# Scores per head in row tiles of 32, and a gated attention state in 32x32 tiles

### What does this kernel compute?

```python
# x, ctx: (32, 256, 256); DH = 32 features per head, 8 heads
q = _layernorm(x); k = v = ctx
cs = cumsum(log_sigmoid(fgate))                     # per head
log_D = where(tril, cs[i] - cs[j] + igate[j], -inf)
D = exp(log_D - max_j log_D)
C = (q @ k.T / sqrt(DH)) * D                        # per head, 256 x 256
normalizer = maximum(abs(sum_j C), exp(-max_log_D))
h = (C / (normalizer + EPS)) @ v
x = x + tanh(g_xattn) * multihead_layernorm(h, outnorm_weight)
z = _layernorm(x)                                   # int8 rows, scale by absmax
x = x + tanh(g_ffn) * (int8(z) @ int8(rhs)) * scales
```

### What does the change do?

The zero-padded query blocks and their copies go. Each head's scores are a matmul over the head's own 32 rows of keys and queries, two heads in turn from two row groups into two banks. All three groups of blocks of two heads per half of the features lie side by side in a bank, 384 columns of it, and VectorE multiplies 768 columns at once, two times per sample, in place of 512 three times. The state is made and used in 32x32 tiles, one for each head. The decay of the queries, before a product over rows on GpSimd followed by transposes on TensorE, is spread over the partitions by a matmul with a constant (`head_pick`) and multiplied into the transposed queries on VectorE. The state is copied out by ScalarE. `z_scale` is computed from tiles of another layout. The order of the calls in the steps of ScalarE, VectorE and TensorE changes. The diff is cut to its core.

```diff
+ROWS = 3
...
-BLOCKS = 3
+PAIRS = 2
...
-        q_blk = sb("q_blk", [P, BLOCKS, HPG, HG * T * P])
...
-        d_sb = sb("d_sb", [P, GROUPS, NH, HALF])
-        c_sb = sb("c_sb", [P, GROUPS, NH, HALF])
+        d_sb = sb("d_sb", [P, HPG, GROUPS, HG, HALF])
+        c_sb = sb("c_sb", [P, HPG, GROUPS, HG, HALF])
         k_dec = sb("k_dec", [P, E])
-        q_dec = sb("q_dec", [P, E])
         q_decT = sb("q_decT", [P, HG, P])
-        state = sb("state", [P, HG, P])
+        state = sb("state", [P, HG, DH])
         u_sb = sb("u_sb", [P, 4, P])
...
-        z_amax = sb("z_amax", [P, T])
-        z_scale = sb("z_scale", [P, 2, T])
+        z_amax = sb("z_amax", [P, 3, 6])
+        z_scale = sb("z_scale", [P, 2, 5, 4])
...
-        decay = sb("decay", [G, 2, P])
-        decay_col = sb("decay_col", [P, 2, 2, QUAD, NH])
+        decay = sb("decay", [G, 2, 2, P])
+        head_pick = sb("head_pick", [G, QUAD, HG, P])
+        decay_col = sb("decay_col", [P, 2, QUAD, NH])
...
-        arg_ps = pb("arg_ps", [P, NH, HALF])
-        qk_ps = [pb("qk_ps0", [P, NH, HALF]), pb("qk_ps1", [P, NH, HALF])]
+        arg_ps = pb("arg_ps", [P, HPG, HG, HALF])
+        qk_ps = pb("qk_ps", [P, PAIRS, 512])
...
+        qk_blocks = qk_ps[:, :, 0:GROUPS * HG * HALF].rearrange("p h (i n j) -> p h i n j", i=GROUPS, n=HG)
...
-            def q_blocks(b):
-
-                if b.exists():
-                    if b.n == 0:
-                        sp.wait_ge(preset, 4)
-                    sp.wait_ge(qT_kept, b.count())
-                    wait(sp, qk_made[HIGH1], b + -BLOCKS)
-                    for h in range(HPG):
-                        rows = slice(DH * h, DH * (h + 1))
-                        sp.dma_start(q_blk[rows, b.n % BLOCKS, h],
-                                     qT[rows, b.n % LONG].rearrange("p g t i -> p (g t i)"))\
-                          .then_inc(blk_loaded[b.n % BLOCKS], 16)
-
...
-            def decayed_q(b):
-
-                if b.exists():
-                    pool.wait_ge(q_rows_done, b.count())
-                    pool.wait_ge(decay_col_kept, quad_of(b).count())
-                    wait(pool, state_made, b + -1)
-                    pool.tensor_tensor(
-                        q_dec[:, :].rearrange("p (h d) -> p h d", d=DH),
-                        q_row[:, b.n % LONG, 1].rearrange("p (h d) -> p h d", d=DH),
-                        decay_col[:, quad_of(b).n % 2, 0, b.n % QUAD].unsqueeze(2).to_broadcast([P, NH, DH]),
-                        ALU.mult).then_inc(q_dec_done, 1)
 
...
             def exponentials(b, i):
                 if b.exists():
                     act.wait_ge(arg_made[i], b.count())
-                    wait(act, c_done[i], b + -1)
-                    act.activation(d_sb[:, i], arg_ps[:, :, :], ACT.Exp).then_inc(exp_done[i], 1)
-
-            def keep_q_decT(b):
-                if b.exists():
-                    act.wait_ge(state_made, b.count())
+                    wait(act, c_done[1], b + -1)
+                    act.activation(d_sb[:, :, i].rearrange("p h n j -> p h (n j)"),
+                                   arg_ps[:, :, :, :].rearrange("p h n j -> p h (n j)"), ACT.Exp).then_inc(exp_done[i], 1)
+
+            def keep_state(b):
+                if b.exists():
+                    act.wait_ge(q_decT_kept, b.count())
                     wait(act, cv_made, b + -1)
-                    act.activation(q_decT[:, :, :].rearrange("p g i -> p (g i)"),
-                                   misc[0][:, HG * P:2 * HG * P], ACT.Copy).then_inc(q_decT_kept, 1)
+                    act.activation(state[:, :, :].rearrange("p g d -> p (g d)"), misc[0][:, 0:HG * DH],
+                                   ACT.Copy).then_inc(state_kept, 1)
 
...
-                    act.activation(decay[:, 0], a_m[:, S + P:2 * S], ACT.Exp, bias=a_m[:, S + P - 1:S + P],
-                                   scale=-1.0)
-                    act.activation(decay[:, 1], a_m[:, 0:P], ACT.Exp, bias=neg_mid[:, :])\
+                    wait(act, state_made, b + -(QUAD + 1))
+                    act.activation(decay[:, quad_of(b).n % 2, 0], a_m[:, S + P:2 * S], ACT.Exp,
+                                   bias=a_m[:, S + P - 1:S + P], scale=-1.0)
+                    act.activation(decay[:, quad_of(b).n % 2, 1], a_m[:, 0:P], ACT.Exp, bias=neg_mid[:, :])\
...
             def step(k):
                 gate_log(k + 3)
-                exponentials(k + -1, HIGH1)
                 z_rows(k + -3)
                 keep_qT(k + 8)
                 q_rows(k + 9)
                 keep_u(k + -1)
+                exponentials(k, LOW)
                 keep_cs(k + 3)
-                keep_q_decT(k)
                 keep_pre(k + 4)
                 keep_a(k + 3)
+                keep_state(k)
+                exponentials(k, HIGH0)
                 round_rows(k + -3)
                 squares(k + -1)
-                exponentials(k, LOW)
+                exponentials(k, HIGH1)
                 keep_gates(k + 4)
                 norm_floor(k + 1)
                 neg_m127(k + 2)
                 norm_squared(k + -1)
-                exponentials(k, HIGH0)
                 decays(k + 2)
...
-            def product(b, i):
-
-                if b.exists():
-                    dve.wait_ge(exp_done[i], b.count())
-                    dve.wait_ge(qk_made[i], b.count())
+            def product(b, half):
+
+                if b.exists():
+                    dve.wait_ge(exp_done[HIGH1], b.count())
+                    dve.wait_ge(qk_made[half], b.count())
                     wait(dve, cv_made, b + -1)
-                    dve.tensor_tensor(c_sb[:, i], d_sb[:, i], qk_ps[(b.n + i) % 2][:, :, :], ALU.mult)\
-                       .then_inc(c_done[i], 1)
-
-            def keep_state(b):
-
-                if b.exists():
-                    dve.wait_ge(q_decT_kept, b.count())
+                    heads = slice(PAIRS * half, PAIRS * (half + 1))
+                    dve.tensor_tensor(c_sb[:, heads].rearrange("p h i n j -> p h (i n j)"),
+                                      d_sb[:, heads].rearrange("p h i n j -> p h (i n j)"),
+                                      qk_ps[:, :, 0:GROUPS * HG * HALF], ALU.mult).then_inc(c_done[half], 1)
+
+            def decayed_q(b):
+
+                if b.exists():
+                    dve.wait_ge(state_made, b.count())
                     wait(dve, cv_made, b + -1)
-                    dve.tensor_tensor(state[:, :, :], misc[0][:, 0:HG * P].rearrange("p (g n) -> p g n", g=HG),
-                                      head_block, ALU.mult).then_inc(state_kept, 1)
+                    dve.tensor_tensor(q_decT[:, :, :], misc[0][:, HG * DH:HG * DH + HG * P].rearrange("p (g i) -> p g i", g=HG),
+                                      qT[:, b.n % LONG, :, 1], ALU.mult).then_inc(q_decT_kept, 1)
 
...
-                    dve.tensor_scalar(z_scale[:, b.n % 2], z_amax[:, :], SCALE_MIN, 1.0 / INT8_MAX,
+                    dve.tensor_scalar(z_scale[:, b.n % 2, :, 0:3], z_amax[:, :, 0:5], SCALE_MIN, 1.0 / INT8_MAX,
...
             def step(k):
                 log_forget(k + 3)
-                product(k + -1, HIGH1)
+                product(k + -1, 1)
                 z_absmax(k + -3)
                 z_scale_of(k + -3)
                 z_inverse(k + -3)
                 x_stats(k + 10)
                 linear(k + -4)
                 negative_a(k + 3)
+                decayed_q(k)
                 scan_m_tile(k + 3)
-                keep_state(k)
                 scan_m_low(k + 3)
                 r_stats(k + -2)
                 r_moments(k + -2)
                 norm_both(k + -1)
                 sum_squares(k + -1)
                 gate_abs(k + 4)
-                product(k, LOW)
                 head_variance(k + -1)
-                product(k, HIGH0)
+                product(k, 0)
                 both_shifts(norms_of_x(k + 10))
...
+                    def columns(quarter):
+                        return arg_rhs[:, parity, heads, quarter].rearrange("k (n h) j -> k h n j", n=HG)
+
...
-            def scores(b, i):
-
-                if b.exists():
-                    if i == LOW:
+            def scores(b, half):
+
+                if b.exists():
+                    if half == 0:
+                        pe.wait_ge(qT_kept, b.count())
                         wait_dma(pe, k_loaded, b)
-                        wait_dma(pe, blk_loaded, b, copies=HPG)
-                    if i < 2:
-                        wait(pe, c_done[i + 1], b + -1)
+                        wait(pe, c_done[1], b + -1)
                     else:
-                        pe.wait_ge(c_done[i - 2], b.count())
-                    bank = qk_ps[(b.n + i) % 2]
+                        pe.wait_ge(c_done[0], b.count())
                     for n in range(HG):
-                        heads = slice(n * HPG, (n + 1) * HPG)
-
-                        def block(keys, t, i0):
-                            c = (n * T + t) * P + i0
```

(118 more changed lines are left out.)

35 lines of the change are left out of this document (17 added, 18 removed).

### Where does the old version spend its time?

One profiled execution on the slowest core, in us unless ns is written; L12 is line 12 of the kernel. 1 busy time (PEld: TensorE's weight loads), 2 busy tenths in 40 slices (PEclk: granted clock), 3 DMA queues, 4 the chain that ended last, 5 costly groups with the idle time before them and its releaser, 6 DMA issues.

```text
span 412.1 us, 12191 instructions
## 1 busy us (share of the span) xinstructions
PE 328.7 (80%) x4044; PEld 242.5 (59%) x4044; DVE 306.3 (74%) x886; ACT 280.9 (68%) x723; POOL 245.9 (60%) x264
## 2 busy tenths in 40 slices
PE   0364389898789879888989889888988898999921
PEld 0233257676567667666767667666766665777710
DVE  1423627787799679977799779967888679998972
ACT  1755246796688678867788668767856666878761
POOL 7003222874687647955588467855677568976563
PEclk9999999999999999999799989998989999999965
DMA  5676765441444555455425644444434331433202
GB/s 175 186 205 198 227 216 153 131 135 46 138 134 157 159 159 157 128 164 157 123 65 168 177 136 146 157 134 132 133 93 114 110 103 44 108 101 106 79 26 76
DMA packets 53550, 55.19 MB, mean 134 GB/s; under 512 B 9896, under 2 KB 44940, under 8 KB 53260
## 3 DMA queue, kind: packets, MB, share of 16 engines
q1 hardware_dynamic: 53488, 54.42, 44.3%
HBM read 36.63 MB, written 8.39 MB: 109 GB/s over the span
## 4 chain that ended last, share of the span: by engine, by line
PE 31%; DVE 27%; issue 17%; ACT 8%; DMA 5%; POOL 4%; DVEq 1%; POOLq 0%; ACTq 0%
PE qk_ps L1112 7%; DMA x_in<-x 5%; PE ub_ps L1178 4%; PE misc L1214 4%; DVE z_amax L970 3%; DVE lin L993 3%; PE u_ps L1138 3%; DVE z_scale L976 3%; DVE c_sb L829 3%; PE misc L1162 3%; ACT z L575 3%; DVE f_st L784 2%; DVE h_var L952 2%; DVE ss L943 2%; DVE r_st L811 2%
## 5 line engine op out<-in xcount | busy, mean ns | idle before, releaser
L1112 PE MATMUL qk_ps<-q_blk,kT 128*128 128x256 f32 (+1 forms) x512 | 101.6, 389 | 0.7 <-DVE c_sb L829 0.7
L1112 PEld LDWEIGHTS qk_ps<-q_blk,kT 128*128 128x128 f32 (+1 forms) x512 | 66.9, 168 | 16.6 <-DVE c_sb L829 3.2
L480 POOL TENSOR_TENSOR y<-y,w_head 128x512 f32<-128x512 f32 x32 | 40.9, 1279 | 54.6 <-DVE y L961 54.6
L829 DVE TENSOR_TENSOR c_sb<-d_sb,qk_ps 128x512 f32<-128x512 f32 x96 | 65.1, 679 | 3.9 <-ACT d_sb L549 2.9
L549 ACT ACTIVATE d_sb<-arg_ps 128x512 f32<-128x512 f32 x96 | 56.7, 591 | 5.0 <-PE arg_ps L1092 3.0
L1138 PE MATMUL u_ps<-c_sb,v_row 64*32 64x64 f32 (+1 forms) x2048 | 48.7, 225 | 1.6 <-DVE c_sb L829 1.6
L1073 PE MATMUL misc<-consts,q_row 128*128 128x128 f32 x128 | 24.0, 320 | 30.0 <-ACT q_row L565 20.1
L409 POOL TENSOR_TENSOR q_dec<-q_row,decay_col 128x256 f32<-128x256 f32 x32 | 19.7, 617 | 46.2 <-PE misc L1165 42.8
L1138 PEld LDWEIGHTS u_ps<-c_sb,v_row 64*32 64x32 f32 (+1 forms) x2048 | 34.5, 108 | 14.6 <-DVE c_sb L829 1.8
L488 POOL TENSOR_TENSOR res<-res,y 128x512 f32<-128x512 f32 x32 | 40.8, 1275 | 2.5
L401 POOL TENSOR_TENSOR res<-res,lin 128x512 f32<-128x512 f32 x32 | 40.7, 1271 | 2.2 <-DVE lin L993 2.2
(11 more groups left out here) (114 smaller groups left out, 724.8 us busy)
## 6 DMA issues: line engine op xcount, KB each, us to landing
x_in<-x SPq DMA_DIRECT2D x32, 256.0 KB, 3.4
kT<-ctx_T SPq DMA_DIRECT2D x32, 256.0 KB, 3.6
c_in<-ctx SPq DMA_DIRECT2D x32, 256.0 KB, 4.5
q_blk<-qT SPq DMA_DIRECT2D x128, 64.0 KB, 2.9
res<-x SPq DMA_DIRECT2D x32, 256.0 KB, 3.1
out<-res SPq DMA_DIRECT2D x32, 256.0 KB, 2.2
arg_rhs<-c_rhs SPq DMA_DIRECT2D x2, 912.0 KB
arg_rhs<-parts SPq DMA_DIRECT2D x48, 8.0 KB, 2.1
```

Source lines behind the costliest of these rows:

```text
L480: pool.tensor_tensor(y_rows, y_rows, w_head[:, :].unsqueeze(1).to_broadcast([P, T, E]), ALU.mult).then_inc(y_weighted, 1)
L829: dve.tensor_tensor(c_sb[:, i], d_sb[:, i], qk_ps[(b.n + i) % 2][:, :, :], ALU.mult)\
L1112: return pe.matmul(bank[keys, heads], kT[:, b.n % KSLOTS, n, t, keys], q_blk[:, b.n % BLOCKS, :, c:c + HALF], start=True, stop=True)
```

### How fast was the old version?

| | before |
|---|---|
| median of 3 runs | 419.67 us |
| the profiled execution's own time | 414.46 us |
| its span in the profile | 412.1 us |
| PE busy (matmul) | 328.7 us, 80% |
| PEld busy (weight load) | 242.5 us, 59% |
| DVE busy (VectorE) | 306.3 us, 74% |
| ACT busy (ScalarE) | 280.9 us, 68% |
| POOL busy (GpSimd) | 245.9 us, 60% |
| DMA moved | 55.19 MB, 134 GB/s |
| mean granted TensorE clock | 0.959 |

### What happened to the run time?

Change in run time: +55.9%.

The changed kernel takes 649.02 us (median of 4 runs, 645.79 to 653.17), against 418.69 us for the kernel before on the same chip. The ratio is 1.559, with an interval from 1.551 to 1.567: 230 us slower. The profiled execution took 653.17 us.

What follows compares the result with a forecast made beforehand. TensorE was taken to bound the kernel; 0.8 us saved on scores and 0.25 us on existing waits, less 0.7 us new idle, gave 0.35 us a step, 11 us over 32 steps: 409 us, range 388 to 442 us.

Steps and rivals of the forecast that it cites:

- the strongest case for a slower kernel: Scores on TensorE: weight loads of 128 columns do not overlap between row groups, scores over 4 us a step, about 455 us.
- the new wait: TensorE before the second half of the scores, which needs both banks and the whole first product: 0.7 us of new idle.
- The scores: TensorE's score matmuls: 1.5 to 2.9 us a step, say 2.3, against 3.1 before, if row groups overlap; 0.8 us saved.
- The product of 768 columns: VectorE's product over 768 elements: about 950 ns each, from 409 ns for 256 and 678 ns for 512.
- `z_scale`: VectorE's z_scale operation: perhaps 0.35 us of its 541 ns saved.
- The state groups: TensorE's state products and the spread decay: come out even, with eight small matmuls for two large ones.
- The existing waits of TensorE at its other groups: Less work on VectorE, GpSimd and the DMA queue shortens these TensorE waits by some 0.25 us a step.

### Why was the prediction wrong?

The forecast was 409 us, with 388 to 442 us as the range, from a sum of 0.35 us gained in each of 32 steps. The kernel took 649 us.

**The main cause is TensorE's granted clock.** It fell from 0.96 to 0.62 of full speed, because much of TensorE's time now goes to matmuls that use 32 of the array's 128 rows. The sum took every duration from rows near full clock and had no term for a change of the clock. This was the step that failed, and neither the range nor the strongest case for a slower kernel (455 us) had it. The runs that show it:

- When the kernel before reads 32 rows instead of 128 in its score matmuls, with nothing else changed, its clock falls from 0.92 to 0.75 and its time rises from 421 to 494 us.
- When nine matmuls a step over the whole array, whose output is thrown away, are added to the changed kernel, its clock rises from 0.62 to 0.90 and its time falls from 649 to 561 us.
- When the same nine read only 32 rows, the clock is 0.60 to 0.64 and the time 725 us.

An engine's busy share says nothing of this: TensorE is busy 80% of the span at clock 0.96 before, 87% at 0.62 in the changed kernel, 86% at 0.90 with the nine whole-array matmuls and 92% at 0.60 with the nine 32-row ones.

How much work the change took off the array can be counted from the shapes. In columns of the full array (records times moving columns times the share of rows and of columns in use), the scores of a sample were 8 x 256 + 8 x 256 / 2 = 3072 and are now 32 x 64 / 4 + 32 x 64 / 8 = 768. Counted by rows alone it is a quarter as well. The two state groups went from 1024 to 256, but only by their columns; by rows alone they stayed the same. The runs above vary the rows, so the effect of the rows is shown and that of the columns is not.

The Trainium skill (TensorE: Matmul & The Clock Gate, What's actually happening) says that the throttled state is the default and that recent activity of the engine releases it, by how busy the engine has been. The two levels agree with this trace. Its busy time alone does not: a TensorE that is busy 92% of the time was granted 0.60, one that is busy 86% was granted 0.90.

**Where the clock falls.** In the changed kernel's profile the clock falls 21 times between 60 and 610 us. Each time TensorE is somewhere between the start of the first and the end of the second half of the scores, some 5 us of a 12.8 us step, which hold the 32-row matmuls, the z transposes and the wait for the product. So the new wait takes part in the cause, as it lies between the thin scores. With five whole-array matmuls a step in this one place the clock rose to 0.84 and the time fell to 548 us.

**How the 230 us divide.** At full clock a step of the changed kernel takes about 12.8 us. This is read off one step of a kernel whose scores read 64 rows (12.8 us, and its score groups last as long as with 32 rows), and off one with nine added matmuls, less the time that they add. Both of these steps hold 1.0 us for the cumulative sums of one quad, and none of the 2.3 us for its gates; each comes once in four steps, which brings the average to 12.6 us. With five added matmuls a step, four steps in a row at full clock take 13.7 us each, about 12.9 without the 0.8 us that the added ones cost. The kernel before took 10.8 us a step, the changed one takes 18.0 us. So about 2 us a step or 64 us come from the new structure, and 5.2 us a step or 166 us from the clock; together 230 us. This division is an estimate, as no run had the changed structure at full clock throughout.

**The scores: the term was mis-sized.** They were put at 2.3 us a step, with a highest value of 2.9, against 3.1 before. At full clock they take two times 1.73 us, 3.5 us. The 3.1 us before was read too high as well: it is three times the length of a group, and the groups overlap with what follows. From start to start they take 1.05, 0.86 and 0.87 us, 2.8 us in all; two of them in TensorE's timeline of the kernel before:

```profile
208.64 1.03 PE L1112 MATMUL qk_ps<-q_blk,kT 128*64 128x256 f32 x8
209.69 0.39 PE L1092 MATMUL arg_ps<-arg_rhs,arg_lhs 114*128 114x512 bf16 x1
209.92 1.03 PE L1112 MATMUL qk_ps<-q_blk,kT 128*128 128x256 f32 x4
210.78 0.39 PE L1189 MATMUL misc<-ident_b,z_q 128*128 128x128 bf16 x4
```

So the gain of 0.8 us was a loss of 0.7 us. That the two row groups would run side by side was right: the records of the two row groups start 6 to 7 ns apart, and with 128 rows, where they can't, a half takes 2.75 us instead of 1.73. What was missed is that a pair of records with 128 weight columns still takes 112 ns for only 64 moving columns, and that each change between 64 and 128 columns leaves 0.15 to 0.20 us between two starts, four times in a half with the one behind it.

The Trainium skill (TensorE: Matmul & The Clock Gate, LDWEIGHTS (loading the stationary operand)) says that a weight load lasts as long as its columns need, whatever its rows, and gives P / 1.2 ns, 107 ns for 128 columns. The trace agrees at full clock: such loads start every 108 to 112 ns, a pair of 32-row ones as well as a single one of 128 rows. At the low clock the pairs start every 213 ns, so there the measurement decides.

**The new wait: named, but undersized.** It was put at 0.7 us. In the full-clock stretches of the changed kernel TensorE idles 1.1 to 2.0 us there, since VectorE does not start the product at once: in the kernel with nine added matmuls a small operation on 128x16 elements (`h_var`), of 1.28 us, stands in front of it. Over the whole span the idle time is 34.0 us, 1.1 us a step.

**What was not in the sum.** The weighted values and the state product between them take 2.9 us a step at full clock (252.32 to 255.20 us in the kernel with nine added matmuls), against 2.0 before. Two things are seen in the single starts there. The halves interleave with the blocks, so the shape of the tile changes seven times instead of four, each with a gap of 0.15 to 0.20 us between starts. And as long as only two heads have their product, only two column groups are in use: two records start in every 56 ns, where before four did. An order of two heads at a time in the kernel before, which came to the other two after four matmuls and kept four records in every 56 ns, cost only 0.6% (0.1 to 1.0%); turns as long as the changed kernel's were not tried by themselves.

**What was right.** The product of 768 columns takes 951 ns, as was put. The products cost VectorE 60.9 us, 4.2 less than before, and `z_scale` fell from 541 to 169 ns. The state groups come out nearly even at full clock, as was put: the product with the state takes 0.57 us in place of 0.54, and making the state with the decay 0.9 us in place of 0.8. With the state over the whole array the changed kernel took 703 us, not less. The existing waits of TensorE at its other groups did shorten, and by more than the 0.25 us that were put: in the four full-clock steps with five added matmuls they come to 0.3 us a step, before to 1.1. What of this is due to the relief of the other engines and what to TensorE's longer step, no run separates.

**Open.** The state over the whole array gave more columns of the array work and yet a lower clock (0.577, one execution). With 64-row scores and four heads in turn on top it was 0.615, where the 64-row scores alone gave 0.727. So neither the rows nor rows times columns, summed over a step, order all these kernels. That all falls lie in one part of the step speaks for the place of the thin groups and of the wait, not their sum; and a low clock stretches the dense groups as well. No run here separates these.

### What carries over to other kernels?

When a change cuts the number of the array's rows that TensorE's matmuls use, price the clock too: ask what the whole kernel takes if every TensorE row doubles, before adding up what the smaller matmuls save. A zero-padded operand may be the cheaper form: here its zeros cost less time than the weight loads and shape changes of small tiles (2.8 us a step against 3.5 at full clock), and keep the rows of the array at work. A wait of 1 to 2 us next to such thin work is dearer than its length. Read the granted clock beside the busy share in every comparison, and test for it by one edit that changes only the rows which a matmul reads.

### What did the runs show of the hardware?

- The granted clock follows how many rows of the array the matmuls use, not TensorE's busy time: 0.92 with 128-row scores and 0.75 with the same scores over 32 rows; 0.89 to 0.90 and 0.60 to 0.64 with the same nine added matmuls over 128 and over 32 rows, at 86% and 92% busy.
- Added work can make a kernel faster: five whole-array bf16 matmuls of 512 columns a step, in the wait between thin groups, took the time from 649 to 548 us.
- Two 32-row tiles into two banks do run side by side in fp32: 64 records take 3.5 us, while over 128 rows they take 5.5 us. With 64 moving columns, pairs of records with 128 weight columns start every 112 ns at full clock, and every 213 ns at the low clock.
- A change of the tile's shape leaves 0.15 to 0.20 us between two starts at full clock. Where the shapes alternate, this can come near the matmuls themselves: 16 weighted-value records of one shape take 0.36 us in all, with one such gap in it.
